# Two layer norms of a decoder's last layers: token statistics on VectorE, the centring folded into the weights

## The diff under test

The fold: once, at step 72 of the cross stage, the centring matrix is multiplied into the query weight and into the product of the last three weights, and ScalarE copies both results into buffers that are no longer used. The norms before QNATC and FINAL no longer have MEAN and VARIANCE. Instead TensorE transposes the uncentred tokens into PSUM (STATS, TOKENS), VectorE takes mean and variance of each token there, and ScalarE does Ln and Exp on two columns. QNATC and FINAL multiply the uncentred `xT` by the folded weights. The transposes of TOKENS, which were there before for the output, now come ahead of FINAL. The recurrence's norm stays as it was. Some semaphores are merged. The finish norm of batch 0 and its FINAL stand together after item 17 of the second batch's attention; before, they were spread between items 17 and 24. Three filler products ahead of the last VARIANCE are gone.

```diff
+def stats_items(n, use):
+    return [("STATS" if use == CAUSAL else "TOKENS", n)]
...
 def query_items(n):
-    return norm_items(n, CAUSAL) + [("QNATC", n), ("QSTACKA", n), ("QSTACKB", n)]
+    return stats_items(n, CAUSAL) + [("QNATC", n), ("QSTACKA", n), ("QSTACKB", n)]
...
 def last_items(n):
-    return [("FINAL", n), ("TOKENS", n)]
+    return [("FINAL", n)]
...
-BESIDE = (at_steps([("KNAT", 0)], [73])
+BESIDE = (at_steps([("FOLD", 0)], [72]) + at_steps([("KNAT", 0)], [73])
...
           + at_steps(query_items(0), [115, 117, 119, 122, 125])
...
-    centre, variance, natural, *stacks = query_items(1)
-    out += [centre, ("CVALUE", (0, 2)), variance, natural, ("CDEN", (0, 1))] + exps(3)[1] + exps(3)[2]
+    stats, natural, *stacks = query_items(1)
+    out += [stats, natural, ("CVALUE", (0, 2)), ("CDEN", (0, 1))] + exps(3)[1] + exps(3)[2]
...
-    out += causal[0:8] + [("COUT", 0)] + causal[8:17] + norm_items(0, FINISH)[0:1] + causal[17:24] + norm_items(0, FINISH)[1:]
-    out += last_items(0) + causal[24:]
-    return out + norm_items(1, FINISH) + last_items(1) + [("TANH", n) for n in range(B)]
+    out += causal[0:8] + [("COUT", 0)] + causal[8:17] + stats_items(0, FINISH) + last_items(0) + causal[17:]
+    return out + stats_items(1, FINISH) + last_items(1) + [("TANH", n) for n in range(B)]
...
# TensorE
+        elif kind == "FOLD":
+            mm(out[:, 0:P], cm[:, C_CENTER, :], wt[:, Q1, :], start=True, stop=True)
+            ins = mm(out[:, P:2 * P], cm[:, C_CENTER, :], g.w123[:, :], start=True, stop=True)
+        elif kind in ("STATS", "TOKENS"):
+
+            before, sem = (("ROUT", n), self.r_added) if kind == "STATS" else (("COUT", n), self.c_added)
+            pe.wait_ge(sem, at[before])
+            for k in range(TPC):
+                ins = tr(out[:, tile(k)], x[:, tile(k)], ident)
...
-                ins = mm(out[:, tile(k)], self.y[n][:, tile(k)], wt[:, Q1, :], start=True, stop=True)
+                ins = mm(out[:, tile(k)], x[:, tile(k)], self.q_fold[:, :], start=True, stop=True)
...
-                ins = mm(out[:, tile(k)], self.y[n][:, tile(k)], g.w123[:, :], start=True, stop=True)
+                ins = mm(out[:, tile(k)], x[:, tile(k)], self.f_fold[:, :], start=True, stop=True)
...
# ScalarE
+        elif kind == "FOLD":
+            copy(self.q_fold[:, :], src[:, 0:P])
+            copy(self.f_fold[:, :], src[:, P:2 * P]).then_inc(self.folded, 1)
+        elif kind in ("STATS", "TOKENS"):
+
+            i, which = at[kind, key], 2 * n + int(kind == "TOKENS")
+            rs = self.tok_rs[which]
+            by, eps = (float(HD), g.eps[:, 5:6]) if kind == "STATS" else (1.0, g.eps[:, 0:1])
+            act.wait_ge(self.t_aggr[kind], i)
+            activation(rs[:, :], self.t_mv[which][:, :, 1], ACT.Ln, bias=eps, scale=by).then_inc(self.t_log, 1)
+            act.wait_ge(self.t_log, self.turned[kind, key])
+            activation(rs[:, :], rs[:, :], ACT.Exp, scale=-0.5).then_inc(self.t_rs, 1)
...
# VectorE
+        elif kind in ("STATS", "TOKENS"):
+
+            which = 2 * n + int(kind == "TOKENS")
+            st, mv = self.t_st[which], self.t_mv[which]
             dve.wait_ge(self.made, self.place[kind, key])
+            for k in range(TPC):
+                ins = v.bn_stats(out=st[:, k, :], in_=src[:, P * k:P * k + P])
+            ins.then_inc(self.t_stats, 1)
+            dve.wait_ge(self.t_stats, self.turned[kind, key])
+            for k in range(TPC):
+                ins = v.bn_aggr(out=mv[:, k, :], in_=st[:, k, :])
+            ins.then_inc(self.t_aggr[kind], 1)
+            if kind == "TOKENS":
+                v.tensor_copy(self.ostage[n][:, :, :], src[:, 0:L].rearrange("p (t e) -> p t e", e=P)).then_inc(self.t_out, 1)
...
         WAITS = {("CSHIFT", (0, 0)): 14, ("GATE", (1, 0)): 2, ("CSHIFT", (0, 1)): 3, ("CEXP", (0, 1, 0)): 3, ("CEXP", (0, 2, 0)): 3,
-                 ("HQT", (1, 0)): 8, ("QSTACKA", 1): 4, ("VARIANCE", (1, FINISH)): 3}
-        ACTS = {"TANH": [x for x in order if x[0] == "VARIANCE"][-1]}
+                 ("HQT", (1, 0)): 8, ("QSTACKA", 1): 4}
+        ACTS = {"TANH": [x for x in order if x[0] == "TOKENS"][-1]}
```

More of the change, by code:

```diff
@@ L635 @@
 QSTEPS = Quantizer.STEPS
-NOT_ON_ACT = ("UP", "DOWN", "RIN", "ROUT", "CMAX", "COUT", "FINAL", "TOKENS", "XAPPLY", "XQUANT", "HQUANT", "KSTACK", "KREST",
+NOT_ON_ACT = ("UP", "DOWN", "RIN", "ROUT", "CMAX", "COUT", "FINAL", "XAPPLY", "XQUANT", "HQUANT", "KSTACK", "KREST",
               "QSTACKB")
@@ L820, in stage_cross @@
         x_added = late.x_added
-        centre_mm, xsq_in = sem("centre_mm"), sem("xsq_in")
-        q_mm, qsq_in, qc_in, qvar_mm, q_ln, qrs_in, q_scaled, q_affine, qnat_mm, q_split, q_res, q_twice, stack_mm, stack_in = (
-            sem(n) for n in ("q_mm", "qsq_in", "qc_in", "qvar_mm", "q_ln", "qrs_in", "q_scaled", "q_affine", "qnat_mm", "q_split",
+        chain_mm, xsq_in = sem("chain_mm"), sem("xsq_in")
+        qsq_in, qc_in, q_ln, qrs_in, q_affine, q_split, q_res, q_twice, stack_mm, stack_in = (
+            sem(n) for n in ("qsq_in", "qc_in", "q_ln", "qrs_in", "q_affine", "q_split",
                              "q_res", "q_twice", "stack_mm", "stack_in"))
@@ L970, in small @@
                     elif kind == "CENTRE":
-                        mm(out[:, 0:L], cm[:, C_CENTER, :], g.xT[:, L * n:L * n + L], start=True, stop=True).then_inc(centre_mm, 1)
+                        mm(out[:, 0:L], cm[:, C_CENTER, :], g.xT[:, L * n:L * n + L], start=True, stop=True).then_inc(chain_mm, 1)
                     elif kind == "QMM":
-                        mm(out[:, 0:L], g.wqc[:, :], g.xT[:, L * n:L * n + L], start=True, stop=True).then_inc(q_mm, 1)
+                        mm(out[:, 0:L], g.wqc[:, :], g.xT[:, L * n:L * n + L], start=True, stop=True).then_inc(chain_mm, 1)
                     elif kind == "QVAR":
@@ L977, in small @@
                         pe.wait_ge(qsq_in, n + 1)
-                        mm(out[:, 0:L], cm[:, C_BMEAN, :], qsq[:, :], start=False, stop=True).then_inc(qvar_mm, 1)
+                        mm(out[:, 0:L], cm[:, C_BMEAN, :], qsq[:, :], start=False, stop=True).then_inc(chain_mm, 1)
                     elif kind == "QNAT":
-                        pe.wait_ge(q_affine, n + 1)
+                        pe.wait_ge(q_affine, 2 * n + 2)
                         for half in range(TPC):
                             ins = mm(out[:, P * half:P * half + P], qa[:, P * half:P * half + P], g.bmat[:, :], start=True, stop=True)
-                        ins.then_inc(qnat_mm, 1)
+                        ins.then_inc(chain_mm, 1)
                     elif kind == "STACK":
@@ L1038, in small @@
                     if kind == "CENTRE":
-                        act.wait_ge(centre_mm, n + 1)
-                        need(act, qvar_mm, n)
+                        act.wait_ge(chain_mm, 4 * n + 1)
+                        need(act, chain_mm, 4 * n - 1)
                         activation(xsq[:, :], src[:, 0:L], ACT.Square, scale=LN_EPS ** 0.5).then_inc(xsq_in, 1)
                     elif kind == "QMM":
-                        act.wait_ge(q_mm, n + 1)
-                        need(act, qvar_mm, n)
+                        act.wait_ge(chain_mm, 4 * n + 2)
+                        need(act, chain_mm, 4 * n - 1)
                         activation(qsq[:, :], src[:, 0:L], ACT.Square).then_inc(qsq_in, 1)
-                        need(act, qnat_mm, n)
+                        need(act, chain_mm, 4 * n)
                         nc.scalar.copy(qa[:, :], src[:, 0:L]).then_inc(qc_in, 1)
                     elif kind == "QVAR":
-                        act.wait_ge(qvar_mm, n + 1)
-                        need(act, q_scaled, n)
+                        act.wait_ge(chain_mm, 4 * n + 3)
+                        need(act, q_affine, 2 * n - 1)
                         activation(root[:, :], src[:, 0:L], ACT.Ln, bias=g.eps[:, 4:5]).then_inc(q_ln, 1)
@@ L1102, in small @@
                         dve.wait_ge(qc_in, n + 1)
-                        v.tensor_tensor(qa[:, :], qa[:, :], root[:, :], ALU.mult).then_inc(q_scaled, 1)
-                        dve.wait_ge(q_scaled, n + 1)
+                        v.tensor_tensor(qa[:, :], qa[:, :], root[:, :], ALU.mult).then_inc(q_affine, 1)
+                        dve.wait_ge(q_affine, 2 * n + 1)
                         v.tensor_scalar(qa[:, :], qa[:, :], g.bias[:, 7:8], g.bias[:, 8:9], ALU.mult, ALU.add).then_inc(q_affine, 1)
@@ L1109, in small @@
                         whole = src[:, 0:L].rearrange("p (h d) -> p h d", d=HD)[:, :, 0:7]
-                        dve.wait_ge(qnat_mm, n + 1)
+                        dve.wait_ge(chain_mm, 4 * n + 4)
                         v.tensor_copy(part(0), whole).then_inc(q_split, 1)
@@ L1296, in __init__ @@
         self.tok_rs = [sb(f"tok_rs{i}", [P, TPC]) for i in range(2 * B)]
+        self.q_fold, self.f_fold, self.folded = g.wqc, g.bmat, sem("folded")
```

(53 more changed lines are left out.)

## The program it belongs to

```python
def _layernorm(x, axis=-1, eps=1e-05):
    m = jnp.mean(x, axis=axis, keepdims=True)
    v = jnp.var(x, axis=axis, keepdims=True)
    return (x - m) / jnp.sqrt(v + eps)
...
x = x + _L1_attn_ref(_layernorm(x), ...)                       # linear recurrence over tokens
x = x + _L1_xattn_ref(ctx_1024, ctx_1024, _layernorm(x), ...)  # qp = norm(x) @ Wq.T / sqrt(8); causal softmax; @ Wo.T
x = x + _L1_ffn_ref(_layernorm(x), ...)                        # tanh(norm(x) @ W @ W1 @ W2 + bias)
```

## The kernel as it stood

| what | value |
|---|---|
| median time of 3 runs | 346.82 us |
| time of the profiled execution | 346.25 us |
| its span, slowest core | 344.3 us |
| TensorE, VectorE, ScalarE busy | 86%, 66%, 62% of the span |
| query norm of batch 1: residual sum written, to scaling of the queries | 299.26 to 302.15 us |
| cross stage: last work of the stage ends | 265.7 us |

### One profiled run, no edit

How to read it: one execution, slowest core, us unless ns; L and a number is a source line. 1 busy time by engine, 2 the same in 40 slices (tenths; PEclk the granted TensorE clock), 3 DMA queues, 4 the chain that set the end, 5 groups by cost and what they waited for, 6 DMA issues and landing times. The chain is left out here.

```text
span 343.9 us, 8998 instructions; the slowest of 8 cores (340.3 to 344.3 us)
## 1 busy us (share of the span) xinstructions
PE 295.7 (86%) x3049; PEld 140.7 (41%) x3049; DVE 226.6 (66%) x455; ACT 214.0 (62%) x354; POOL 79.5 (23%) x149
## 2 busy tenths in 40 slices
PE   7586998789889988999998899987997888888873
PEld 3245676536532333323334233323535344444442
DVE  0385964659788787788876997896224876346322
ACT  1165436555367868878795787978774455473653
POOL 5046319148101021010112252233000120214100
PEclk9988999899999999999999999999999999999997
DMA  7999322220322220000000000000000000000001
GB/s 130 300 310 294 122 72 107 102 106 37 97 76 104 103 103 5 0 3 2 0 2 3 2 4 0 2 3 0 3 2 0 3 2 1 2 0 4 2 0 31
DMA packets 6668, 18.39 MB, mean 53 GB/s; under 512 B 912, under 2 KB 2912, under 8 KB 6624
## 3 DMA queue, kind: packets, MB, share of 16 engines
q1 hardware_dynamic: 6128, 17.65, 15.9%
q10 hardware_dynamic: 496, 0.16, 0.2%
HBM read 15.91 MB, written 1.90 MB: 52 GB/s over the span
## 5 line engine op out<-in xcount | busy, mean ns | idle before, releaser
L1131 DVE TENSOR_REDUCE mpart<-banks 128x2 f32<-128x802 f32 x128 | 122.3, 990 | 23.3 <-PE banks L921 22.3
L1087 ACT ACTIVATE pT<-banks 128x1024 f32<-128x1024 f32 (+1 forms) x104 | 105.8, 1023 | 32.7 <-PE banks L934 31.9
L949 PE MATMUL acc<-pT,v 128*9 128x256 f32 (+1 forms) x832 | 64.4, 381 | 0.4 <-ACT accS L1081 0.2
L921 PE MATMUL banks<-Kst,Qu 64*128 64x401 f16 x256 | 42.1, 335 | 6.8 <-DVE mpart L1131 2.9
L934 PE MATMUL banks<-Qs,Kst 64*128 64x256 bf16 (+1 forms) x416 | 41.0, 274 | 4.0 <-ACT pT L1087 2.0
L934 PEld LDWEIGHTS banks<-Qs,Kst 64*128 64x128 f16 (+1 forms) x416 | 13.0, 95 | 49.4 <-issue 49.4
L921 PEld LDWEIGHTS banks<-Kst,Qu 64*128 64x128 bf16 x256 | 14.0, 93 | 30.0 <-issue 26.8
L949 PEld LDWEIGHTS acc<-pT,v 128*9 128x9 f32 (+1 forms) x832 | 12.4, 88 | 22.0 <-issue 21.4
L1743 DVE TENSOR_REDUCE c_nmax<-lring 128x2 f32<-128x256 f32 (+1 forms) x32 | 15.7, 549 | 7.5 <-PE lring L1440 7.3
L310 PE MATMUL pv<-wvc,xcols 128*128 128x256 f32 x64 | 17.9, 419 | 0.7 <-DVE vs L486 0.7
L486 DVE SCALAR_TENSOR_TENSOR vs<-pv,tscale,bvb 128x256 f32<-128x256 f32 x32 | 13.8, 476 | 6.1 <-PE pv L310 5.9
(11 more groups left out here) (337 smaller groups left out, 463.1 us busy)
## 6 DMA issues: line engine op xcount, KB each, us to landing
Kst<-kscr SPq DMA_DIRECT2D x32, 200.1 KB
xnat<-in_x_rows_dram SPq DMA_DIRECT2D x4, 512.0 KB, 12.4
xcols<-in_x_cols_dram SPq DMA_DIRECT2D x4, 512.0 KB, 15.3
ctxT<-in_ctx_cols_dram SPq DMA_DIRECT2D x2, 800.5 KB, 11.7
kscr<-khl SPq DMA_DIRECT2D x4, 400.2 KB
wt<-in_weights_dram SPq DMA_DIRECT2D x1, 576.0 KB, 18.4
cm<-in_const_mats_dram SPq DMA_DIRECT2D x1, 512.0 KB, 15.5
wt<-in_weights_dram SPq DMA_DIRECT2D x1, 320.0 KB, 3.7
```

What stands on the lines that cost most here:

```text
L921: ins = mm(out[:, o, 0:UCOL], Qu[b][64 * o:64 * o + 64, 2 * q + i, P * half:P * half + P], keys.Kst[b][64 * o:64 * o + 64, 2 * q + i, 400 ...
L949: ins = mm(acc[32 * i:32 * i + HD + 1, 0:L], keys.v9[b][0:r, kt, 4 * q + i, :], pT[s % PBUF][0:r, i % 2, L * (i // 2):L * (i // 2) + L], s ...
L1087: activation(pT[s % PBUF][0:r, :, :], two_banks("SCORES", s)[0:r, :, :], ACT.Exp).then_inc(exp_done, 1)
L1131: v.tensor_reduce(mpart[gr % 2][:, half, 2 * i:2 * i + 2, c], two_banks("PAIR", n)[:, :, 0:UCOL], AX.X, ALU.max)\
```

## Expected

The prediction took the gain from chains of waits, not from a busy engine. Its terms, 1.3 + 0.2 - 0.65 - 0.1 - 0.8 = -0.05 us, meant no change: 346.7 us, range 345.0 to 348.3.

## Timing with the edit

Slower: a run takes 0.67% more time than it did.

The changed kernel takes 348.45 us (median of 20 runs), the kernel before 346.44 us beside it. The ratio is 1.0067, with a 95% interval of 1.0047 to 1.0087: slower by some 2 us. The forecast was 346.7 us with a range from 345.0 to 348.3. The mean span of the eight cores over many runs is steadier than the time of the slowest core: 344.5 us after against 342.3 us before, without the few runs in which the cores of one die are some per cent longer at a lower clock.

The account below looks back on a forecast made before the run.

Parts of the forecast that it names:

- The wait at the end of the cross stage: End of the attention stage: TensorE meets the query stack early, waits some 2 us for splits; stage ends 1.3 us later.
- The finish norm of batch 0: Finish norm: variance product leaves TensorE, but FINAL stands ahead of four maxima on VectorE; 0.1 us gained.
- slower case: Maxima behind FINAL hold up the last attention group and the 2 us wait is on the path: 348.6 us.
- The fold: Attention loop: two added products and two copies cost 0.2 us.
- The query norm of batch 1: Same exchange on the same kind of chain, with a VALUES group less between: about 0.65 us gained.
- The tail: Batch 1's end: Ln about 1.45 us after the transposes; table load and Tanh about 0.8 us earlier.

## Afterwards

### Why the prediction was wrong

It forecast no change, 346.7 us, by a sum of five terms that came out at about zero; the kernel took 348.45 us against 346.44 us.

The main cause is a wait that the new list of items puts into the end of the cross stage. The steps 115, 117, 119, 122 and 125 were given to five items and now go to four, so the first query stack of batch 0 moved from step 122 to 119, and TensorE stands idle for 1.73 us until VectorE has split the queries, with the last value products behind it. With the two stacks put back to steps 122 and 125 and nothing else, the kernel took 346.34 us, 1.0003 of before (0.9973 to 1.0033): the loss is gone. The wait costs twice, by its length and by the half clock that follows it on most cores: with filler products put into this wait and into a second one in the late stage, and both left in place, the mean span of the eight cores fell from 344.5 to 343.4 us, about half of the way back to the 342.3 us of before.

Point by point:

- **The wait at the end of the cross stage: seen, but sized at full clock.** The prediction put the stage's end 1.3 us later, from a wait of some 2 us. On the three cores that kept full clock it is 1.24 us (14.53 against 13.29 us), from a wait of 1.73 us. On the other five the granted clock behind the wait is 0.50, so that five filler products take 1.25 us in place of 0.72, and the stretch takes 15.24 to 15.82 us, 1.95 to 2.53 us more than before. This is the step that failed: the wait was priced as idle time alone, though TensorE had work at its back that then ran at half clock. With filler products in both waits, and the waits left as they are, all cores took 14.53 us. The Trainium skill, in "TensorE: Matmul & The Clock Gate", section "What's actually happening", says that a gate sets TensorE's clock to one of two levels by how busy the engine has been. The rows of this case agree: on a fallen core the granted clock is 1.00 ahead of the end of the wait and 0.50 behind it, and with the wait filled it stays at 1.00.
- **The finish norm of batch 0: the hold-up on VectorE taken as harmless.** A gain of 0.1 us was forecast, with FINAL ahead of four maxima. At full clock the stretch from the first to the third shift copy of batch 1's attention takes 8.47 us against 8.51 us, so that term holds. But two cores fell to half clock there and took 9.42 and 9.72 us. With FINAL put back behind the maxima and the stacks put back too, the stretch took 7.80 us on all cores and the kernel 345.43 us (0.9977 of before, 0.9948 to 1.0006): the order cost about 0.7 us even at full clock, against what the shorter norm could have given. The prediction had named a slower case of 348.6 us, with these maxima held up and 2 us of wait on the path. The time came out close to it, but partly by luck: at full clock the wait cost 1.24 us, and the rest came from a half clock that the slower case did not contain.
- **The fold: 0.2 us forecast.** It costs 0.8 us in the attention loop (64.73 against 63.93 us). Alone in the kernel before, it left 0.2 us from the first shift copy to the Tanh (246.68 against 246.47 us), since stretches without its work became shorter, and the kernel took 346.61 us, 0.9999 of before (0.9968 to 1.003). That the trace ends at the forecast 0.2 us is luck: the loop lost four times as much.
- **The query norm of batch 1: 0.65 us gained, forecast; 0.60 us measured** (3.37 to 2.77 us). This step was right.
- **The tail: 0.8 us gained, forecast; 0.47 us measured** (4.70 to 4.23 us). The Ln comes 0.8 us earlier after the last sum, as forecast (2.83 to 2.03 us), but the Exp then starts 0.68 us after the Ln in place of 0.35 us. About 0.3 us of the forecast gain was no work of the norm. The old chain, from which the forecast was taken, holds a pause of 0.34 us on ScalarE ahead of the square; the new chain was forecast without one, and the pause came back ahead of the Exp. With the fold alone added to the kernel before, it is gone, and the old chain reaches the Ln in 2.54 us.

The sum by measured terms, from the first shift copy to the Tanh: +0.8 for the fold, -0.2 and -0.2 in the two stretches that got shorter without a change in them, +1.24 for the wait, -0.6, -0.04 and -0.47 for the three norms make +0.5 us at full clock (247.0 against 246.47 us). The median core takes 248.25 us, 1.2 us more than a core at full clock, and the slowest 249.16 us. Over the runs the same two parts show in the mean span of the eight cores, which is 342.3 us before, 344.5 us after and 343.4 us with the waits filled: about 1.2 us for the half clock (95% interval 0.8 to 1.6) and about 1.0 us for the rest (0.7 to 1.4). In the time of the slowest core this division is not settled, because filling the waits lowered the median by 0.65 us (347.8 us, 1.0033 of before, 0.9996 to 1.0069), within the uncertainty of the two.

### What to carry to other kernels

When an item leaves a list that is laid onto fixed steps, look where the items behind it slide: here the stack came to stand one producer's latency too early on an engine that works in order, and cost more than the shorter norms gave. Price such a wait twice, as idle time and as the work behind it at half clock, and read it core by core, since the slowest core sets the time. Put waiting items behind work that is ready; filler products in the wait only bring back the clock.

### What the runs showed that was not expected

- The same idle time of 1.73 us was followed by half clock on five cores and by full clock on three, in one execution. Between two cores that fell the cost still differed: 15.24 and 15.82 us for the stretch.
- Cores at full clock repeat a stretch of 13 us within 0.02 us; most of the difference between them is there before the attention loop. The first shift copy starts between 90.07 and 94.09 us before, and between 90.30 and 93.94 us after.
- The pause of 0.34 us in the tail, between the end of a semaphore wait and ScalarE's next instruction (elsewhere in the tail some 0.06 us), goes with a place in ScalarE's instruction stream and not with the norm. Counted over ScalarE's records, semaphore waits included, it stands ahead of the 828th on all eight cores, and that is the square before the change and the Exp after it. With the fold alone, which puts three more records ahead, the 828th is a semaphore wait among the last softmax denominators, and no pause shows. A pause of 0.32 to 0.36 us also stands ahead of the 60th and the 572nd, which are 768 and 256 records earlier, in these three kernels. Why is not shown by the runs, nor why the fold makes two other stretches shorter by 0.1 to 0.2 us.
- In the profiled execution after the change, cores 2 and 5 both start the first shift copy at 93.94 us. Core 2 stays at full clock in both waits and ends its span at 344.8 us, core 5 falls in both and ends it at 346.9 us.
